# Where the gathers and maxima for the last block's input scale are done

### What is the reference?

```python
e = jnp.stack([tbl_0[ids[:, 0]], ..., tbl_7[ids[:, 7]]], axis=1)      # (2048, 8, 1024)
t = jnp.tanh(relu(e[:, not_idx] @ Wn1 + bn1) @ Wn2 + bn2)
iv = e.at[:, not_idx, :].set(t)
def pair_fuse(pairs, W1, b1, W2, b2):
    v = concatenate([iv[:, pairs[:, 0]], iv[:, pairs[:, 1]]], axis=-1)
    return relu(v @ W1 + b1) @ W2 + b2
and_out = pair_fuse([[0, 1], [2, 3]], Wa1, ba1, Wa2, ba2)
or_out = pair_fuse([[4, 5]], Wo1, bo1, Wo2, bo2)
z = (and_out.sum(1) + or_out.sum(1) + einsum('bfh,f->bh', iv, remaining)) / count
h = concatenate([z, dense_ctx], axis=1)
h = maximum(h @ W_top1 + b_top1, 0.0)
h = maximum(h @ W_top2 + b_top2, 0.0)
y = h @ W_top3
```

### What does the change do?

Each of the first three blocks now does 18 gathers and maxima in a half block instead of 16: the 32 of its own and 4 for the last block (fields 0 to 3 of its tiles 1, 2 and 3, one tile for each block). The last block does its remaining 20 in its first half block, and its second half block has none. The scale that needs them, and the scales of the AND stage that follow from it, are worked out inside the last half block instead of behind it. On the SyncE queue the four transposes of the second NOT slot's tiles stand in one row instead of three and one, and weight slice 1 is asked for behind the transposes of the AND rows, not between them.

```diff
+SEEN_AHEAD = F // 2
+SEEN_BLOCK = SEEN + SEEN_AHEAD
+SEEN_HALF = SEEN_BLOCK // NOTS
+SEEN_LAST = SEEN - (BLOCKS - 1) * SEEN_AHEAD
 SEEN_FIRST = [(0,), (1,), (2,), (), (), (), (3,), (4,)]
-SEEN_SECOND = [(5,), (6, 7), (8,), (9, 10), (11,), (12, 13), (14,), (15,)]
+SEEN_SECOND = [(5,), (6, 7), (8, 9), (10, 11), (12,), (13, 14), (15,), (16, 17)]
+LAST_SECOND = [(5,), (6, 7), (8, 9), (10, 11), (12, 13), (14, 15), (16, 17), (18, 19)]
-SECOND_AT = (2, 3, 4, 5)
+SECOND_AT = (1, 2, 3, 4)
...
             job_load(last, 2)
-            for t in range(RT - 1):
+            for t in range(RT):
                 turn_next(last, 1, t)
             job_store(last, 2)
             job_load(last, 3)
-            turn_next(last, 1, RT - 1)
             sp.wait_ge(job_stored, 16 * (1 + KT))
             first_slice(0)
             for t in range(RT):
                 turn(not_halves[t], turned_not[t], R0_AND - RT + t, 1, t)
-                if t == 1:
-                    first_slice(1)
-            for m in range(2, KT // 2):
+            for m in range(1, KT // 2):
                 first_slice(m)
...
+            def seen_row(n, last):
+                if last:
+                    t, f = (0, n) if n < F else (1 + (n - F) // SEEN_AHEAD, SEEN_AHEAD + (n - F) % SEEN_AHEAD)
+                elif n < SEEN:
+                    t, f = n // F, n % F
+                else:
+                    return seen_ahead[:, n - SEEN:n - SEEN + 1]
+                return stage[:, 0, t, C_ALL + f:C_ALL + f + 1]
...
+                if not last:
+                    pool.tensor_copy(seen_ahead[:, :], idx[:, bass.ds(i + (LAST_TILE + 1), 1), C_ALL:C_ALL + SEEN_AHEAD]
+                                     .rearrange("p t f -> p (t f)")).then_inc(staged, 1)
...
+                    if final:
+                        next_rows(0)
+                        over_partitions(X_JOB, 1, asked + 1, i, 3 * NOTS)
+                        over_partitions(X_PREV, 1, asked + 2, i, 3 * NOTS)
+                        for t in range(1, RT):
+                            next_rows(t)
+                        for s in range(2):
+                            hold(t_stored[s], 16 * (1 + NOTS * RT // 2))
+                        for t in range(RT):
+                            first_fresh(t)
+                        over_partitions(X_JOB + 1, 1, asked + 3, i, 3 * NOTS)
+                        continue
...
-                        for k in SEEN_FIRST[m]:
-                            see(i, j * (SEEN // NOTS) + k)
+                        for k in () if final else SEEN_FIRST[m]:
+                            see(i, j * SEEN_HALF + k, last)
...
+                        if m == RT and final:
+                            known(1)
+                            step(V.tensor_copy(col(x_max, BLOCKS), col(all_max, X_PREV)))
+                            step(V.tensor_copy(col(x_max, BLOCKS + 1), col(x_max, 1)))
+                            scales_from(x_up, x_down, x_max)
...
-                            for k in SEEN_SECOND[n]:
-                                see(i, j * (SEEN // NOTS) + k)
+                            for k in () if final else (LAST_SECOND if last else SEEN_SECOND)[n]:
+                                see(i, j * SEEN_HALF + k, last)
...
+                            if final and n == 5:
+                                pair_scales(X_BA1, 0, AND_PAIRS, S_A1, U_FA)
+                            if final and n == 7:
+                                rem_scales()
```

More of the change, by code:

```diff
@@ L99 @@
 SEEN = F * RT
+SEEN_AHEAD = F // 2
+SEEN_BLOCK = SEEN + SEEN_AHEAD
+SEEN_HALF = SEEN_BLOCK // NOTS
+SEEN_LAST = SEEN - (BLOCKS - 1) * SEEN_AHEAD
+LAST_TILE = TILES - RT
 SEEN_FIRST = [(0,), (1,), (2,), (), (), (), (3,), (4,)]
-SEEN_SECOND = [(5,), (6, 7), (8,), (9, 10), (11,), (12, 13), (14,), (15,)]
+SEEN_SECOND = [(5,), (6, 7), (8, 9), (10, 11), (12,), (13, 14), (15,), (16, 17)]
+LAST_SECOND = [(5,), (6, 7), (8, 9), (10, 11), (12, 13), (14, 15), (16, 17), (18, 19)]
 TAKE_AT = 5
 FIRST_AT = (1, 2, 3, 5)
-SECOND_AT = (2, 3, 4, 5)
+SECOND_AT = (1, 2, 3, 4)
 PARTS = F + NOTS
@@ L173, in build @@
         stage = sb("stage", [P, 2, RT, COLS], i32)
+        seen_ahead = sb("seen_ahead", [P, SEEN_AHEAD], i32)
         part_max = sb("part_max", [P, 14])
         all_max = sb("all_max", [P, 14])
-        piece = sb("piece", [P, 16])
+        piece = sb("piece", [P, SEEN_LAST + 1])
         up = sb("up", [P, 12])
@@ L379, in _ @@
             step_turns(last, 0)
-            sp.wait_ge(staged, 2 * BLOCKS)
+            sp.wait_ge(staged, 3 * BLOCKS - 1)
             sp.wait_ge(rem_ready, 17)
@@ L504, in not_block @@
                     hold(not_in[t], i * (16 * NOTS) + 32)
-                hold(seen_done, i * SEEN + 1)
+                hold(seen_done, i * SEEN_BLOCK + 1)
                 pool.tensor_copy(stage[:, 0, :, :], idx[:, bass.ds(i * RT, RT), :]).then_inc(staged, 1)
                 pool.tensor_copy(stage[:, 1, :, :], idx[:, bass.ds(i * RT + RT, RT), :]).then_inc(staged, 1)
-                hold(staged, i * 2 + 2)
+                if not last:
+                    pool.tensor_copy(seen_ahead[:, :], idx[:, bass.ds(i + (LAST_TILE + 1), 1), C_ALL:C_ALL + SEEN_AHEAD]
+                                     .rearrange("p t f -> p (t f)")).then_inc(staged, 1)
+                hold(staged, i * 3 + (2 if last else 3))
                 for j in range(NOTS):
                     asked = 5 + 3 * j
+                    final = last and j == 1
                     def look(k):
[L513 to L517, removed]
+                        n = j * SEEN_HALF + k
+                        hold(seen_done, i * SEEN_BLOCK + max(n, 1))
+                        gather(seen[n % 2], table, ALL_ROWS - 1, seen_row(n, last)).then_inc(seen_in[n % 2], 16)
                     def next_rows(t):
@@ L541, in not_block @@
                         over_partitions(X_ROW + 1, 2, asked + 2, i, 3 * NOTS)
-                    elif not last:
+                    else:
                         over_partitions(X_ROW, 1, asked + 2, i, 3 * NOTS)
[L544 to L562, removed]
+                    for t in range(RT - 1):
+                        next_rows(t)
+                        if t < 2:
+                            look(5 + t)
+                    over_partitions(X_JOB + 1, 1, asked + 3, i, 3 * NOTS)
+                    next_rows(RT - 1)
+                    at = 7
+                    if last:
                         for s in range(2):
@@ L566, in not_block @@
                             first_fresh(t)
-                            look(7 + t)
-                    for k in range(7 + ((RT, 2)[j] if last else 0), SEEN // NOTS):
+                            look(at)
+                            at += 1
+                    for k in range(at, SEEN_LAST if last else SEEN_HALF):
                         look(k)
@@ L573, in _ @@
             not_block(BLOCKS - 1, last=True)
-            over_partitions(X_PREV, 1, 5 + 3 * NOTS * BLOCKS)
             hold(biased, BLOCKS * NOTS * KT)
@@ L598, in _ @@
                 pool.tensor_copy(stage[:, 1, :, :], idx[:, bass.ds(i * RT + RT, RT), :]).then_inc(staged, 1)
-                hold(staged, i * 2 + (2 * BLOCKS + 2))
+                hold(staged, i * 2 + (3 * BLOCKS + 1))
                 def place(n):
@@ L632, in _ @@
                 pool.tensor_copy(stage[:, 1, :, :], idx[:, bass.ds(i * RT + RT, RT), :]).then_inc(staged, 1)
-                hold(staged, i * 2 + (4 * BLOCKS + 2))
+                hold(staged, i * 2 + (5 * BLOCKS + 1))
                 for n in range(2 * RT):
@@ L1241, in slot_scales @@
                 scale_from(U_X + j, col(all_max, X_ROW + j), i, per)
-                bound = col(piece, 15)
+                bound = col(piece, SEEN_LAST)
                 step(V.scalar_tensor_tensor(out=bound, in0=col(all_max, X_ROW + j), scalar=col(u, V_BOUND),
@@ L1306, in hidden_lo, with see @@
                 V.tensor_tensor(Hb[:, 1, m, :], tmp[:, m % 2, :], Hb[:, 0, m, :], ALU.subtract).then_inc(h_split, 1)
[L1308 to L1313, removed]
+            def see(i, n, last=False):
+                dve.wait_ge(seen_in[n % 2], i * (16 * SEEN_HALF) + 16 * (n // 2 + 1))
+                largest(col(piece, n if last else n % SEEN_HALF), seen[n % 2]).then_inc(seen_done, 1)
             def part(i, p):
@@ L1324, in part, with scales_from, pair_scales, rem_scales @@
                                        op0=ALU.mult, op1=ALU.add).then_inc(part_done, 1)
+            def scales_from(up_to, down_to, value):
+                step(V.tensor_scalar(down_to[:, :], value[:, :], LEAST, None, ALU.max))
+                step(V.tensor_scalar(down_to[:, :].bitcast(i32), down_to[:, :].bitcast(i32), EXPONENT, None,
+                                     ALU.bitwise_and))
+                step(V.tensor_scalar(down_to[:, :], down_to[:, :], 2.0 ** -14, None, ALU.mult))
+                step(V.reciprocal(up_to[:, :], down_to[:, :]))
+            def pair_scales(bias, k, pairs_n, s, weights):
```

(48 more changed lines are left out.)

### Where does the old version spend its time?

The page is one execution under the profiler, slowest core; times in us unless marked ns, Lnnn a source line. Parts: engine busy times, 40 slices in busy tenths (PEclk is TensorE's granted clock), DMA queues, the critical chain, the costliest instruction groups (busy, mean ns, idle before and its releaser), DMA issues.

```text
span 2122.8 us, 26010 instructions
## 1 busy us (share of the span) xinstructions
PE 2065.5 (97%) x9184; PEld 927.3 (44%) x9184; DVE 1023.0 (48%) x1299; ACT 543.3 (26%) x642; POOL 638.8 (30%) x601
## 2 busy tenths in 40 slices
PE   8998999999999995999999999999999999999999
PEld 3443444444444442444444444444444444444444
DVE  7756756757566554457356544735652211212112
ACT  3643322313223221221132122213112121111122
POOL 0103322333223332554454254446431110201101
PEclk9999999999999997999999999999999999999999
DMA  8357576486575899786477468747956641815406
GB/s 342 112 157 200 189 237 186 151 247 192 181 207 173 255 200 284 135 177 128 129 162 162 92 156 142 153 111 168 231 166 224 110 103 31 161 40 99 112 20 109
DMA packets 417179, 341.42 MB, mean 161 GB/s; under 512 B 363560, under 2 KB 363944, under 8 KB 409148
## 3 DMA queue, kind: packets, MB, share of 16 engines
q1 hardware_dynamic: 333180, 169.43, 35.6%
q0 software_dynamic: 78336, 146.97, 23.9%
q10 hardware_dynamic: 5568, 23.76, 2.9%
HBM read 348.26 MB, written 50.43 MB: 188 GB/s over the span
## 4 chain that ended last, share of the span: by engine, by line
PE 64%; DMA 18%; DVE 10%; issue 6%; ACT 1%; POOL 1%; SPq 0%; POOLq 0%; DVEq 0%; ACTq 0%
PE mm L653 58%; DMA side<-in_table,stage 9%; DMA rows<-in_table,stage 5%; PE mm L667 4%; DVE piece L1170 3%; DMA Wt<-in_table,stage 2%; DVE part_max L1170 2%; DVE few L1170 1%; PE tl L759 1%; DVE X L1352 1%; DMA X<-in_w2ta 1%; DVE Hb L1306 1%; DMA X<-halves 0%; DMA Wt<-t_rows,stage 0%; SPq L337 0%
## 5 line engine op out<-in xcount | busy, mean ns | idle before, releaser
L653 PE MATMUL mm<-X,W 128*128 128x512 f16 x6144 | 1333.3, 380 | 32.1 <-DMA X<-Wt 22.6
L653 PEld LDWEIGHTS mm<-X,W 128*128 128x128 f16 x6144 | 600.8, 98 | 764.6 <-issue 34.2
L653 PE MATMUL mm<-W,Hb 128*128 128x512 f16 x1536 | 336.9, 381 | 11.4 <-DVE Hb L1306 11.0
L473 POOL DMA_INDIRECT rows<-in_table,stage x160 | 175.9, 1100 | 445.1 <-DVE X L1265 163.0
L653 PEld LDWEIGHTS mm<-W,Hb 128*128 128x128 f16 x1536 | 150.1, 98 | 197.0 <-DVE Hb L1306 14.4
L1306 DVE TENSOR_TENSOR Hb<-tmp,Hb 128x512 f16<-128x512 f32 x128 | 88.3, 691 | 305.4 <-ACT tmp L1012 283.9
L473 POOL DMA_INDIRECT side<-in_table,stage x128 | 148.8, 1162 | 222.3 <-DVE piece L1170 187.5
L653 PE MATMUL mm<-Hb,Fw 128*128 128x512 f16 x768 | 169.0, 379 | 0.0
L1170 DVE TENSOR_REDUCE piece<-side 128x1 f32<-128x1024 f32 x56 | 68.2, 1219 | 169.4 <-DMA side<-in_table,stage 169.2
L1323 DVE SCALAR_TENSOR_TENSOR Wt<-rows,few,Wt 128x1024 f32<-128x1024 f32 x80 | 102.7, 1284 | 92.9 <-DMA rows<-in_table,stage 89.5
L1323 DVE SCALAR_TENSOR_TENSOR Wt<-side,few,Wt 128x1024 f32<-128x1024 f32 x80 | 102.8, 1285 | 60.0 <-DMA side<-in_table,stage 49.8
(11 more groups left out here) (190 smaller groups left out, 1319.3 us busy)
## 6 DMA issues: line engine op xcount, KB each, us to landing
X<-in_pair_w SPq DMA_DIRECT2D x16, 1024.0 KB, 9.8
pair_split<-X SPq DMA_DIRECT2D x16, 1024.0 KB
t_rows<-acc ACTq DMA_DIRECT2D x32, 512.0 KB
W<-pair_split SPq DMA_DIRECT2D x16, 1024.0 KB, 7.9
W<-in_wn SPq DMA_DIRECT2D x2, 4096.0 KB, 19.8
Wt<-b_row POOLq DMA_DIRECT2D x16, 512.0 KB, 5.1
rem_split<-rows SPq DMA_DIRECT2D x12, 512.0 KB, 5.5
X<-in_w2ta SPq DMA_DIRECT2D x8, 512.0 KB, 13.5
```

Of the source, the lines that this page charges most:

```text
L473: return pool.indirect_dma_start(dst, None, source, bass.IndirectOffsetOnAxis(ap=index, axis=0), bounds_check=bound, oob_is_err=False)
L653: last = pe.matmul(bank, a(pa), b(pb), start=(n == 0), stop=(n == 3 * len(pairs) - 1 and not more))
```

### How fast was the old version?

| what | value |
|---|---|
| median of 3 runs | 2129.49 us (2128.04 to 2151.12) |
| time of the profiled execution | 2124.56 us |
| its span in the profile | 2122.8 us |
| TensorE busy | 2065.5 us, 97% |
| VectorE busy | 1023.0 us, 48% |
| GpSimd busy | 638.8 us, 30% |
| mean granted clock | 0.992 |
| DMA over the span | 341.42 MB, mean 161 GB/s |

### What was expected?

The prediction took the first stage to be bound by the loop of the maxima, with only two gathers under way. It summed 2129.5 + 44 + 3 - 21 - 4 = 2151 us, forecast 2149 us, range 2112 to 2174.

### Did it help?

Change in run time: +1.5%.

The changed kernel takes 2167.82 us (median of 4 runs, 2163.31 to 2174.18) against 2129.72 us of the kernel before (median of 4, 2128.04 to 2151.12): 1.0151 times as long, with a 95% interval of 1.0101 to 1.0201. The profiled execution took 2167.15 us, its span 2165.4 us against 2122.8 us, which is 42.6 us more. A run that is over 1.5% longer than the fastest of its kernel, at a lower granted clock, is left out of the ratios.

A forecast was written before the change was run, and what follows sets the result against it.

The forecast's parts named there:

- The loop of the maxima bounds the first stage, so there is no slack for more of them: First stage: two gathers under way, period 84.7 us against TensorE's 83 us a half block, so added maxima lengthen it.
- A trip costs 3.7 us, twelve cost 44 us: First six half blocks: two added gathers with maxima each, 3.7 us apiece, together 44 us of path.
- The four further maxima ahead of the last half block cost 3 us: Seventh half block: four added gathers with maxima, counted at 3 us since VectorE can catch up in the last one.
- About 21 us of the gap go, and 4 us of clock come back: TensorE's 22.64 us idle before 828.01 us: about 21 us go; granted clock of 0.95 behind it recovers some 4 us.
- The scale work costs nothing under the matmuls: The scale work moves under the matmuls and was claimed to cost nothing.
- The sum of 2151 us, 2149 us forecast: Whole kernel: terms give 2151 us; 2149 us said, as part of the added gathers may fit into waits for transposes.
- the range given: Whole kernel's time: between 2112 and 2174 us.

### Why was the prediction right in its direction and short in its size?

The main cause of the 38 us: the kernel's first stage is paced by a loop in which only two gathers are under way, and the change adds twelve trips to it. With the maxima placed as before, leaving the twelve in or out moves the start of the last half block by 44.3 us (765.73 against 721.45 us) and the time by 28.9 us (2145.3 against 2116.3 us). The second cause is where the change puts the maxima: in a second layer, each eviction of a matmul bank from the fourth on stands behind one maximum, and so one gather, more (behind up to three more in the seventh half block). With that alone put back, the changed kernel took 2145.3 us instead of 2170.0 us on the same chip, 24.7 us less. Against them stands what the change gains, the gap ahead of the AND stage above all. A third buffer, with all the work and the new placing, gave 2112.2 us: both costs are the loop's depth, not VectorE's work and not the bytes.

How large the loss is in all differs between the measurements. The 38 us are the distance of the first one, 2167.8 against 2129.7 us. On the chip on which the placing was put back, the kernel before took 2143.2 us (2125.0 to 2158.1), and the changed one, run once, only 26.8 us more.

Point by point:

- *The loop of the maxima bounds the first stage, so there is no slack for more of them.* Right. The page before shows VectorE busy 48% and the chain of waits running through gather after gather with a period of 84.7 us against 83 us of matmuls. The kernel before was only just at this limit, its half blocks from the second on taking 82.9 to 85.4 us. With a third buffer added to the changed kernel they took 82.9 to 88.6 us, instead of 91.5 to 95.0.
- *A trip costs 3.7 us, twelve cost 44 us.* Right for the stage: 44.3 / 12 = 3.7 us on average. In the kernel's time they cost 28.9 us, in part since without them TensorE waits 9.52 us for turned rows in the AND stage and with them 0.55 us. As for the size of one gather, the median in the longest half block after was 4.2 to 4.3 us from issue to landing, and 5.6 to 6.2 us for the added ones. By the Trainium skill, page "DMA: Bandwidth & Descriptors", section "Anatomy of one DMA — SWDGE (gpsimd) path", a transfer takes about 2.0 us and its bytes over 436 GB/s, which is an estimate of 3.2 us for these 512 KB; the trace's figure is longer, and it decides.
- *The four further maxima ahead of the last half block cost 3 us.* Too small with the new placing. With the twelve gone, taking the four out as well shortened half block 7 by 2.0 us and the last one by 5.5 us. In the changed kernel itself the last half block grew by 10.9 us, of which 7.2 us went with the old placing (93.93 against 86.73 us). What stays there is 3.7 us.
- *About 21 us of the gap go, and 4 us of clock come back.* Right for the AND stage: 22.64 us and 2.9 us (91.11 against 88.22 us for 408 matmuls). But the clock was put down as a gain alone. In the half blocks it fell from 1.00 to between 0.96 and 0.98 behind the new stops, and TensorE was busy 18 us longer there with the same matmuls.
- *The scale work costs nothing under the matmuls.* Nothing in the traces contradicts it: no TensorE wait names it, and a kernel that keeps it, without the twelve trips and the new placing, took 0.9899 times the kernel before (0.9797 to 1.0002).
- *The sum of 2151 us, 2149 us forecast.* This is the step that failed: it counted how many maxima are added, and took their places among the evictions for free. The diff's lists of places were read as bookkeeping. In the two traces, the kernel with the trips and without the new placing has a span 20.3 us over that of the kernel before (2143.1 against 2122.8 us), where the sum had put 22 us; the placing adds the other 22.3 us to 2165.4 us. The median times can't confirm the first of these: that kernel took 2145.3 us, only 1.0026 times (0.9988 to 1.0063) the kernel before on the same chip. The measured 2167.8 us was inside the range given.

By the starts on TensorE the placing's share is 7.2 us in the first seven half blocks, 7.2 us in the last and 6.0 us of the AND stage's wait for turned rows (6.60 against 0.55 us), 20.4 us of the 22.3 us between the two spans (2165.4 and 2143.1 us).

The causes don't add. With the new placing and 16 maxima a half block the kernel took 2176.9 us, more than with 18. There the transposes of three half blocks took 18 to 23 us instead of 8 to 10, the gathers beside them slowed as well, and a maximum that waited 24.95 us for its gather kept an eviction and so TensorE waiting, for as long as 19.42 us at once. All four kernels with that placing and 16 gathers show slow transposes, in two or three half blocks each; the changed kernel, seen twice, and those with the old placing don't. What in the order of the transfers slows them was not isolated, and stays open. It means that how much of the 50.6 us ahead of the last half block "the trips" carry can be told with the old placing only.

The share of busy time doesn't give this loop away. The Trainium skill, page "Perfetto Trace Analysis", section "Roofline", says that a kernel whose matmul and memory use are both low is bound by latency. That condition isn't met in the changed kernel's longest half block, from 493 to 588 us, where TensorE is busy for 86.27 of 95 us, and yet a third buffer shortened it to 84.1 us. What shows the waiting there is the row of the DMA engines, which stand still in many slices while VectorE waits for gathers. The tenths of their busy time in 40 slices of that stretch:

```profile
DMA  7279996050077000034008999999999965060057
```

### What carries over to other kernels?

Before moving work into "free" time of an engine that is 48% busy, ask how many transfers its loop keeps under way: if VectorE waits for a gather at every step, one step more costs the period of the loop (3.7 us of the stage here), not the instruction (1.2 us). In an in-order queue, put work that empties a bank ahead of work that waits for a transfer; moving the last five of the eight evictions of a half block behind at least one maximum more, in seven half blocks, cost 25 us here. And a buffer that is free in this stage may be worth more than any placing: with the third one the changed kernel took 2112.2 instead of 2167.8 us, 56 us less.

### What did the runs show of the hardware?

Transposes by DMA beside gathers can fall into a much slower regime: the packets of their queue took 0.123 us each instead of 0.035 us, with the DMA engines shown as busy nearly throughout and moving 158 GB/s instead of 317. The medians of the transposes in a half block were 17 to 24 us instead of 8 to 12. The kernel before, with nothing changed but the places of the maxima among the evictions, had it in its one trace too. The cause is not known.

TensorE's granted clock fell behind short stops. In the half blocks from the second on, single waits of up to 4.2 us came with a mean clock of 0.96 to 0.98, where it had been 1.00 with waits of at most 1.6 us.
